# Loading the turned rows of four blocks beside TensorE's turning of the other five

## The diff under test

For blocks 4 to 7 the host gives the core's own 512 rows a second time, turned (k on the partitions), as `adj_turned`. Each is a load of the same shape through the same ring, right behind the block's own load, so the ring carries 68 loads instead of 64. ScalarE and VectorE split `at_hi` and `at_lo` for these blocks straight from the ring slot in SBUF; the slot is free once the last of its four tiles has been split. TensorE turns the own rows of blocks 0 to 3 and 8 only (16 of 32 column tiles). `plan()` leaves every other step where it was.

```diff
--- before.py
+++ after.py
@@ -55,6 +55,17 @@
 OWN_AT = [0] + [4] * 7 + [0]
 
 
+GIVEN = [4, 5, 6, 7]
+
+
+ARRIVALS = []
+for _b in range(BLOCKS):
+    for _load in range(FIRST_LOAD[_b], FIRST_LOAD[_b + 1]):
+        ARRIVALS.append(("adj", _load))
+        if _b in GIVEN and _load == FIRST_LOAD[_b] + OWN_AT[_b]:
+            ARRIVALS.append(("turned", _b))
+
+
 PIECE_TABLE = []
 for _load in range(LOADS):
     _size = LOAD // 2 if _load == 0 else LOAD // 4 if _load == LOADS - 1 else LOAD
@@ -107,6 +118,11 @@
     return c < FIRST_CHUNK[1] and (c == 0 or x_group(c) != x_group(c - 1))
 
 
+def turned_through(kt):
+
+    return sum(block_of_kt(k) not in GIVEN for k in range(kt + 1))
+
+
 def plan():
 
     beside = {name: {} for name in ("turn", "evict", "copy_y", "turn_y", "scale", "high", "low", "second")}
@@ -118,7 +134,8 @@
         after, tiles = FIRST_CHUNK[b + 1], WIDTHS[b] // P
         own = CHUNKS_THROUGH[own_load(b)]
         for j in range(tiles):
-            add("turn", own + j, FIRST_KT[b] + j)
+            if b not in GIVEN:
+                add("turn", own + j, FIRST_KT[b] + j)
             add("evict", own + j + 3, FIRST_KT[b] + j)
         if b == LAST:
             continue
@@ -135,7 +152,7 @@
     return beside
 
 
-def heat_layernorm(nc, x, adj, evals, t, out):
+def heat_layernorm(nc, x, adj, adj_turned, evals, t, out):
     beside = plan()
 
     with ExitStack() as ctx:
@@ -219,9 +236,17 @@
         rows_ready_act = sem("rows_ready_act")
         rows_ready_dve = sem("rows_ready_dve")
 
+        def place(kind, number):
+            return ARRIVALS.index((kind, number)) % RAW
+
         def raw_chunk(c):
             load, start, size = CHUNK_TABLE[c]
-            return raw[:, load % RAW, start:start + size]
+            return raw[:, place("adj", load), start:start + size]
+
+        def raw_turned(kt):
+            b = block_of_kt(kt)
+            j = kt - FIRST_KT[b]
+            return raw[:, place("turned", b), j * OWN:(j + 1) * OWN]
 
         def x_raw(first, end):
 
@@ -230,6 +255,9 @@
 
         def x_raw_group(g):
             return x_raw(g * XT, (g + 1) * XT)
+
+        def turned_tile(kt):
+            return raw_turned(kt) if block_of_kt(kt) in GIVEN else turn_ps[:, kt % OT]
 
         def split_chunk(parts, c):
             return parts[:, c % SPLIT, :CHUNK_TABLE[c][2]]
@@ -247,8 +275,11 @@
                 return first_loaded[start * 2 // LOAD], 16
             if load == LOADS - 1:
                 return last_loaded[start * 4 // LOAD], 16
-            before = [k for k in range(1, load) if k % RAW == load % RAW]
-            return raw_loaded[load % RAW], 16 * (len(before) + 1)
+            return whole_loaded("adj", load)
+
+        def whole_loaded(kind, number):
+            at = ARRIVALS.index((kind, number))
+            return raw_loaded[at % RAW], 16 * sum(at % RAW == k % RAW for k in range(1, at + 1))
 
         def spectrum(parts, kt):
             b = block_of_kt(kt)
@@ -262,22 +293,33 @@
 
         @block.sync
         def _(sp):
-            for load, start, size in PIECE_TABLE:
-                if (load, start) in X_AHEAD_OF:
-                    k = X_AHEAD_OF.index((load, start))
-                    first, end = X_PIECES[k]
-                    sp.dma_start(x_raw(first, end), x[:, first * C:end * C]).then_inc(x_loaded[k], 16)
-                if RAW - X_SLOTS <= load < RAW:
-
-                    sp.wait_ge(x_lo_ready, (load - (RAW - X_SLOTS) + 1) * XG // X_SLOTS)
-                if load >= RAW and start == 0:
-
-                    sp.wait_ge(a_lo_ready, CHUNKS_THROUGH[load - RAW])
-                    b = block_of_load(load - RAW)
-                    if load - RAW == own_load(b):
-                        sp.wait_ge(turned, FIRST_KT[b + 1])
-                sp.dma_start(raw[:, load % RAW, start:start + size], adj[load][:, start:start + size]
-                             ).then_inc(loaded(load, start)[0], 16)
+            for at, (kind, number) in enumerate(ARRIVALS):
+                if RAW - X_SLOTS <= at < RAW:
+
+                    sp.wait_ge(x_lo_ready, (at - (RAW - X_SLOTS) + 1) * XG // X_SLOTS)
+                if at >= RAW:
+                    gone, left = ARRIVALS[at - RAW]
+                    if gone == "turned":
+
+                        sp.wait_ge(at_lo_ready, FIRST_KT[left + 1])
+                    else:
+
+                        sp.wait_ge(a_lo_ready, CHUNKS_THROUGH[left])
+                        b = block_of_load(left)
+                        if left == own_load(b) and b not in GIVEN:
+                            sp.wait_ge(turned, turned_through(FIRST_KT[b + 1] - 1))
+                if kind == "turned":
+                    sp.dma_start(raw[:, at % RAW], adj_turned[GIVEN.index(number)]).then_inc(whole_loaded(kind, number)[0], 16)
+                    continue
+                for load, start, size in PIECE_TABLE:
+                    if load != number:
+                        continue
+                    if (load, start) in X_AHEAD_OF:
+                        k = X_AHEAD_OF.index((load, start))
+                        first, end = X_PIECES[k]
+                        sp.dma_start(x_raw(first, end), x[:, first * C:end * C]).then_inc(x_loaded[k], 16)
+                    sp.dma_start(raw[:, at % RAW, start:start + size], adj[load][:, start:start + size]
+                                 ).then_inc(loaded(load, start)[0], 16)
 
             sp.wait_ge(rows_ready_dve, OT // 2)
             sp.dma_start(out[:, OT // 2:], out_sb[:, OT // 2:]).then_inc(out_stored, 16)
@@ -310,11 +352,14 @@
                 act.activation(split_chunk(a_hi, c), raw_chunk(c), ACT.Copy).then_inc(a_hi_ready, 1)
 
             def evict_high(kt):
-                act.wait_ge(turned, kt + 1)
+                if block_of_kt(kt) in GIVEN:
+                    act.wait_ge(*whole_loaded("turned", block_of_kt(kt)))
+                else:
+                    act.wait_ge(turned, turned_through(kt))
                 if kt >= TURNED:
 
                     act.wait_ge(second_done, kt - TURNED + 1)
-                act.activation(at_hi[:, kt % TURNED], turn_ps[:, kt % OT], ACT.Copy).then_inc(at_hi_ready, 1)
+                act.activation(at_hi[:, kt % TURNED], turned_tile(kt), ACT.Copy).then_inc(at_hi_ready, 1)
 
             def copy_y(b):
                 act.wait_ge(chunk_done, FIRST_CHUNK[b + 1])
@@ -384,7 +429,7 @@
 
             def evict_low(kt):
                 dve.wait_ge(at_hi_ready, kt + 1)
-                dve.tensor_tensor(at_lo[:, kt % TURNED], turn_ps[:, kt % OT], at_hi[:, kt % TURNED].bitcast(F32),
+                dve.tensor_tensor(at_lo[:, kt % TURNED], turned_tile(kt), at_hi[:, kt % TURNED].bitcast(F32),
                                   ALU.subtract).then_inc(at_lo_ready, 1)
 
             def scale_y(b):
@@ -485,7 +530,7 @@
                 for u in range(OT):
                     start = u * WIDTHS[b] + j * P
                     last = pe.transpose(turn_ps[:, kt % OT, u * P:(u + 1) * P],
-                                        raw[:, own_load(b) % RAW, start:start + P], ident[:])
+                                        raw[:, place("adj", own_load(b)), start:start + P], ident[:])
                 last.then_inc(turned, 1)
 
             def turn_y(b):
@@ -543,6 +588,7 @@
         return nc.dram_tensor(name, shape, F32, kind=kind).ap()
 
     heat_layernorm(nc, dram("x", [P, NT * C], "ExternalInput"), dram("adj", [LOADS, P, LOAD], "ExternalInput"),
+                   dram("adj_turned", [len(GIVEN), P, LOAD], "ExternalInput"),
                    dram("evals", [P, KT], "ExternalInput"), dram("t", [P, 1], "ExternalInput"),
                    dram("out", [P, OT, C], "ExternalOutput"))
     return nc
@@ -567,6 +613,10 @@
             blocked = blocked.reshape(NT // tiles, P, LOAD)
             for load in range(FIRST_LOAD[b], FIRST_LOAD[b + 1]):
                 loads[load] = blocked[group_of_load(load)]
-        given.append({"x": np.ascontiguousarray(mine), "adj": loads, "evals": evals_by_tile, "t": t_everywhere})
+        turned = np.zeros((len(GIVEN), P, LOAD), adj.dtype)
+        for i, b in enumerate(GIVEN):
+            own = rows[:OWN, STARTS[b]:STARTS[b] + WIDTHS[b]].reshape(OWN, WIDTHS[b] // P, P)
+            turned[i, :, :OWN * WIDTHS[b] // P] = own.transpose(2, 1, 0).reshape(P, -1)
+        given.append({"x": np.ascontiguousarray(mine), "adj": loads, "adj_turned": turned, "evals": evals_by_tile, "t": t_everywhere})
     results = run_bass_kernel_spmd(build_program(), given, core_ids=list(range(CORES))).results
     return np.concatenate([r["out"].transpose(1, 0, 2).reshape(OWN, C) for r in results])
```

## The computation

```python
# x: 4096 x 128, adj: 4096 x 4096, evals: 4096, t: 1, all float32
coefs = jnp.exp(-evals * jnp.clip(t[0], 1e-08, None))[:, None]
x_spec = jnp.einsum('nk,nc->kc', adj, x)
out = jnp.einsum('nk,kc->nc', adj, coefs * x_spec)
x = _layernorm(x + out, axis=-1)   # no scale or shift, eps 1e-5
```

## The kernel as it stood

| | |
|---|---|
| median of 3 runs | 245.88 us (245.46 to 246.06) |
| the profiled execution | 245.36 us, span 243.8 us on its slowest core |
| spans of the 8 cores | 241.6 to 243.8 us |
| PE busy | 228.2 us, 94% of the span |
| PE weight loads | 190.2 us, 78% |
| DVE busy | 186.6 us, 77% |
| ACT busy | 161.8 us, 66% |
| queue of the ring loads | 69.34 MB, 85.1% of 16 DMA engines' span |
| share of the chain that ended last: PE | 92% (transposes of the own rows 6%) |

### Profiler output for the unedited kernel

The page is one execution under the profiler, slowest core; times in us unless marked ns, Lnnn a source line. Parts: engine busy times, 40 slices in busy tenths (PEclk is TensorE's granted clock), DMA queues, the critical chain, the costliest instruction groups (busy, mean ns, idle before and its releaser), DMA issues.

```text
span 243.8 us, 3910 instructions; the slowest of 8 cores (241.6 to 243.8 us)
## 1 busy us (share of the span) xinstructions
PE 228.2 (94%) x1152; PEld 190.2 (78%) x1152; DVE 186.6 (77%) x205; ACT 161.8 (66%) x200; POOL 0.7 (0%) x6
## 2 busy tenths in 40 slices
PE   4099999999999999999999999999999999999991
PEld 2099977788778888888888888888888888889960
DVE  1065998777999898989698977996699669996314
ACT  3364887658786977688386876867398458955212
POOL 1000000000000000000000000000000000000000
PEclk9999999999999999999999999999999999999999
DMA  5999999999999999999999999999999999500001
GB/s 77 230 386 327 344 345 332 358 332 336 348 337 359 329 344 333 343 343 319 348 343 341 336 355 325 354 344 339 344 343 323 332 315 311 218 1 3 0 0 44
DMA packets 10819, 69.73 MB, mean 286 GB/s; under 512 B 1456, under 2 KB 1712, under 8 KB 2736
## 3 DMA queue, kind: packets, MB, share of 16 engines
q1 hardware_dynamic: 10368, 69.34, 85.1%
q10 hardware_dynamic: 432, 0.15, 0.2%
HBM read 69.22 MB, written 0.26 MB: 285 GB/s over the span
## 4 chain that ended last, share of the span: by engine, by line
PE 92%; DMA 3%; ACT 1%; DVE 1%; issue 1%; ACTq 0%; DVEq 0%
PE y_ps L466 25%; PE y_ps L462 25%; PE y_ps L463 24%; PE turn_ps L487 6%; DMA t_sb<-t 3%; PE o_ps L504 3%; PE o_ps L508 3%; PE o_ps L505 3%; PE yt_ps L519 2%; PE yt_ps L497 2%; ACT L344 1%; PE o_ps L474 0%; DVE stats L429 0%; PE turn_ps L536 0%; ACT a_hi L310 0%
## 5 line engine op out<-in xcount | busy, mean ns | idle before, releaser
L382 DVE TENSOR_TENSOR a_lo<-raw,a_hi 128x1024 fp32r<-128x1024 f32 (+1 forms) x131 | 151.7, 1196 | 26.9 <-ACT a_hi L310 26.3
L310 ACT ACTIVATE a_hi<-raw 128x1024 fp32r<-128x1024 f32 (+1 forms) x131 | 129.3, 1032 | 32.9 <-DMA raw<-adj 24.2
L462 PE MATMUL y_ps<-a_hi,x_hi 128*128 128x512 f32 (+1 forms) x288 | 106.5, 376 | 7.6 <-ACT a_hi L310 7.6
L463 PE MATMUL y_ps<-a_hi,x_lo 128*128 128x512 f32 (+1 forms) x288 | 104.5, 369 | 0.0
L466 PE MATMUL y_ps<-a_lo,x_hi 128*128 128x512 f32 (+1 forms) x288 | 81.0, 370 | 0.2
L462 PEld LDWEIGHTS y_ps<-a_hi,x_hi 128*128 128x128 f32 x288 | 55.2, 192 | 17.0 <-issue 8.2
L463 PEld LDWEIGHTS y_ps<-a_hi,x_lo 128*128 128x128 f32 x288 | 55.2, 192 | 8.9
L466 PEld LDWEIGHTS y_ps<-a_lo,x_hi 128*128 128x128 f32 x288 | 51.0, 190 | 11.1 <-issue 2.2
L387 DVE TENSOR_TENSOR at_lo<-turn_ps,at_hi 128x512 fp32r<-128x512 f32 x32 | 21.9, 684 | 0.0
L317 ACT ACTIVATE at_hi<-turn_ps 128x512 fp32r<-128x512 f32 x32 | 18.6, 580 | 1.2 <-PE turn_ps L487 1.2
L487 PE MATMUL turn_ps<-ident,raw 128*128 128x128 f32 x128 | 19.2, 272 | 0.0
(11 more groups left out here) (36 smaller groups left out, 46.4 us busy)
## 6 DMA issues: line engine op xcount, KB each, us to landing
raw<-adj SPq DMA_DIRECT2D x62, 1024.0 KB, 23.0
raw<-adj SPq DMA_DIRECT2D x2, 512.0 KB, 9.7
raw<-x SPq DMA_DIRECT2D x1, 1024.0 KB, 14.6
raw<-adj SPq DMA_DIRECT2D x4, 256.0 KB, 20.7
raw<-x SPq DMA_DIRECT2D x1, 768.0 KB, 11.0
raw<-x SPq DMA_DIRECT2D x1, 256.0 KB, 3.3
out<-y_sb ACTq DMA_DIRECT2D x1, 128.0 KB, 1.7
out<-y_sb SPq DMA_DIRECT2D x1, 128.0 KB, 2.0
```

Source lines behind the costliest of these rows:

```text
L310: act.activation(split_chunk(a_hi, c), raw_chunk(c), ACT.Copy).then_inc(a_hi_ready, 1)
L382: dve.tensor_tensor(split_chunk(a_lo, c), raw_chunk(c), split_chunk(a_hi, c).bitcast(F32), ALU.subtract).then_inc(a_lo_ready, 1)
L462: pe.matmul(y, x_hi[:, n], hi[:, columns], start=c == FIRST_CHUNK[b] and i == 0, stop=False)
L463: pe.matmul(y, x_lo[:, n], hi[:, columns], start=False, stop=False)
```

## A guess before measuring

TensorE and DMA were both taken as full; the saved turns would go into waits for loads, then VectorE's backlog would make s_hi 1.1 us late: 245.88 + 1.1 = 247.0 us, range 244.0 to 249.8.

## Measured

The edit cost 0.67% of the run time.

| | before | the change |
|---|---|---|
| median of 6 runs | 245.97 us (245.46 to 246.23) | 247.22 us (246.12 to 248.88) |
| spans of the cores, profiled execution | 241.6 to 243.8 us | 242.6 to 244.6 us |
| PE busy on its slowest core | 228.2 us | 223.3 us |
| queue of the ring loads | 69.34 MB, 85.1% | 73.54 MB, 89.8% |

The ratio is 1.0067, 95% interval 1.0046 to 1.0088: slower by 0.7%. TensorE has less to do and the kernel takes longer; its runs also lie further apart than before. The profiled execution of the change took 246.12 us, the fastest of its six, and that of the kernel before 245.36 us: the traces account for 0.8 of the 1.25 us.

The account below looks back on a forecast made before the run.

Parts of the forecast that it names:

- Removed: 16 turns, 7.5 us of TensorE: On TensorE, 16 of 32 turns go; a chunk takes 1.36 us without one, 1.83 with: 16 x 0.47 = 7.5 us less.
- Added: four loads, 12.4 us of DMA: In the core's full DMA stream, four more loads of 1.05 MB and 3.09 us each add 12.4 us.
- The lead of the loads is used up, and TensorE's gain goes into waits: Blocks 6 and 7: load 57 lands at 207.6 us instead of 195.2, so TensorE's gain is spent waiting.
- VectorE's row of work behind load 60 sets the end, 1.1 us late: Block 7's end: VectorE's backlog of 14.2 us ends at 232.1, s_hi at 232.7, 1.1 us late for TensorE.
- one stream speed: Ring loads: DMA full at 339 GB/s, each load 3.09 us; landing 2 to 3 us earlier could give about 244 us.
- The granted clock: On TensorE, gaps could cost it granted clock, taking the time up to 250 us; no separate chance given.

## Review

### Why the prediction's time was right, and where its way to it was wrong

The prediction was 247.0 us, slightly slower, and 247.22 us was measured. Loads are counted here from 0 to 63 without the turned ones; load 57 is the first behind block 7's turned load, and loads 60 to 63 are those of the last block. Step by step:

**Removed: 16 turns, 7.5 us of TensorE.** Right in size. With the turns gone and nothing loaded in their place the kernel took 240.10 us against 247.49 beside it, 7.4 us less.

**Added: four loads, 12.4 us of DMA.** Right: the last load landed at 225.9 us instead of 213.8 on the profiled execution's slowest core, 12.1 us later.

**The lead of the loads is used up, and TensorE's gain goes into waits.** Right, and this is the main cause of the outcome: the loads land so much later that TensorE stands and waits for them, and what it saves ahead of such a wait is lost. Call a load's lead the time from its landing to the end of TensorE's products of its first chunk; in no trace was it under 3.3 us, and about 3.4 us is the least in the wide blocks. Before, load 57 had a lead of 13.1 us; in the change it landed at 206.7 us instead of 195.0 (207.6 was predicted) and its products ended at 210.1 instead of 208.1, a lead of 3.4 us. TensorE had 5.5 us less to do by then and was 2.0 us later.

Where the gain went is seen on core 2 in how late TensorE is against the kernel before. At load 40 it was 1.4 us early, by the turns of block 4; at load 41, behind block 5's turned load, 1.0 us late; at load 48 0.7 us early, at load 49 2.5 us late; at load 57 2.0 us late. So the waits began at block 5 and not only in blocks 6 and 7, and on this core next to nothing was left to wait for at load 57 (0.1 us). Behind it the turns of block 7 came back (0.1 us late at load 61), and 0.9 us was lost again ahead of load 62, as told below. That the prediction let TensorE want load 57 at 206.3 us before is a small misreading (206.27 is the start of the last product before it, which ended at 206.72) and changes nothing in the sum.

That it is the lead that counts was tried with bytes and turns kept equal: beside a kernel before of 246.94 us, with blocks 6 and 7 alone given turned the kernel took 245.30 us (ratio 0.9917), and with blocks 1 and 2 alone, whose loads 9 and 17 had a lead of only 4.4 and 4.5 us before, 253.22 us (1.0225).

**VectorE's row of work behind load 60 sets the end, 1.1 us late.** This step failed, though its size came out. The prediction let VectorE's backlog end at 232.1 us with the scaling of block 7, and so the high part `s_hi` come 1.1 us late for TensorE's second products. VectorE ended it at 230.84 us, and `s_hi` was ready at 231.62, just when TensorE would have come to it at the old pace (231.6); TensorE came to it only at 232.38:

```profile
230.16 0.68 DVE L444 TENSOR_TENSOR s_sb<-yt_ps,coef 128x512 f32<-128x512 f32 x1
...
230.99 0.63 ACT L376 ACTIVATE s_hi<-s_sb 128x512 fp32r<-128x512 f32 x1 [1.82 <-DVE s_sb L444]
...
232.38 0.40 PE L549 MATMUL o_ps<-at_hi,s_hi 128*128 128x512 f32 x1
```

(These are lines of the change's timeline, core 2.) VectorE's row began 0.5 us sooner than predicted, as load 60 landed at 216.1 us and not at 216.8, and took 13.5 us and not 14.2: VectorE starts the operations of a backlog closer together than they take. One low part of 1.22 us and four half ones of 0.69 took 3.63 us in a row, where the durations add to 3.98. What was last instead, on this core, is ScalarE's order (same timeline):

```profile
223.11 1.06 ACT L352 ACTIVATE a_hi<-raw 128x1024 fp32r<-128x1024 f32 x1 [0.71 <-DMA raw<-adj]
...
224.60 1.56 ACT L352 ACTIVATE a_hi<-raw 128x1024 fp32r<-128x1024 f32 x2
...
226.07 0.57 ACT L369 ACTIVATE y_sb<-y_ps 128x512 f32<-128x512 f32 x1
...
226.89 0.63 PE L542 MATMUL yt_ps<-ident,y_sb 128*128 128x128 f32 x4 [0.67 <-ACT y_sb L369]
```

Load 62 landed at 223.0 us, 11.7 later than before. ScalarE then had its two chunks to split, an eviction and the first piece of load 63 before it came, in program order, to the copy `y_sb` at 226.07. Before, it had made this copy long ahead of its use:

```profile
220.14 0.58 ACT L324 ACTIVATE y_sb<-y_ps 128x512 f32<-128x512 f32 x1
```

TensorE stood 0.67 us for the copy, and no wait as long came behind it. The first products of load 61 ended 0.1 us later than before, those of load 62 1.0 us, and the span 0.8 us. So what set the end on core 2 is again the landing of a late load, through ScalarE's order, and not VectorE's work. Four other cores waited 0.2 to 0.6 us for this copy, three not at all. That the sum came out at 247.0 is in this step luck: 1.1 us was counted for an engine that was not last, and 0.8 us came from another wait. Luck is also in the 0.2 us between forecast and median: the profiled execution, the fastest of six, accounts for 0.8 of the 1.25 us, and the rest is not traced.

**What the prediction did not have: the ring slot.** A turned load holds its slot from its landing to the last of its four splits, five loads later, and SyncE issues in order. With the turned loads cut to 64 of 2048 columns but their slots kept, the kernel took 245.22 us against 246.94, 1.7 us less, where taking the slots away too gave 7.4 us on another chip (240.10 against 247.49). On the mean of the cores' spans the two are 3.9 and 7.4 us. In the change itself this is not the cost: the DMA share stayed at 0.97 to 1.02 in each window of 10 us from 100 to 220 us, and the last load is late by what four loads take. There SyncE waits as long for these slots (waiting instruction, what ended it, us in total, times, longest),

```profile
SPq L304 <- DVE at_lo L432: 61.0, 3, 20.8
```

but the megabytes of the turned loads keep the DMA engines busy meanwhile. So the slot alone takes half of the gain or more, and in the change the bytes fill the pauses that the slot makes: the two do not add up. With the turned loads two loads later, the slot held for less time, the kernel took 251.47 us and the change beside it 251.25: no difference, though another wait, for the copy `y_sb`, had grown meanwhile.

**The size of the outcome hangs on the chip.** The same change took 251.25 us against 247.49 (ratio 1.0154) on another chip, where its last load landed 3.9 us later than on the first. The forecast took one stream speed for given. The four loads alone, read by nobody and with TensorE turning everything, took 254.08 us beside a kernel before of 246.94 (ratio 1.0266) on a third chip with a stream of like speed. By these two the turns taken away return 1.1% of the 3% that they are worth (2.8 of 7.4 us; 3.4 us by the medians, 1.7 by the mean of the cores' spans), a comparison across chips and thus only rough. What stands behind the last wait fits it: of all the turns only those of block 7, 1.9 us, stand behind load 57.

**The granted clock.** The prediction held it possible that gaps on TensorE cost it clock, up to 250 us. In the profiled change four cores had 3.4 us at 1.2 GHz ahead of load 57, and there it only shortened the wait for that load. Where it fell at load 57 itself, it did cost time at the end: on core 4 load 58's products came 1.4 us later behind load 57's than on the cores without it, and with the four loads alone the slowest core had 6.8 us at the lower clock there.

The Trainium skill, HBM Reference, section Specifications (TRN2), gives an effective 358 GB/s for each core of a pair; in these traces the stream ran at 339 GB/s before and at 316 to 346 in the change's windows of 10 us from 100 to 220 us, below that figure and in either kernel as full as it got. The Trainium skill, Perfetto Trace Analysis, section Optimization Strategy, says of gaps that come back on the engine that should be full that they can mean too few buffers for the next tile; with the turned loads cut to 64 columns the trace of the slowest core agrees: the DMA fell to 68% and 91% busy at the turned slots of two successive blocks.

### What to carry to other kernels

When one engine's work is traded for bytes in a stream that is already full, the price is not the bytes' time but that time less the lead which the stream has at that point: compare, load by load, the landing with the end of the first use, and find the least that the pipe needs. Trade only where the lead is long; here two blocks late in the kernel gained 0.8% and two early ones lost 2.3%, with the same bytes. Of the work taken away count only what stands behind the last wait: 1.9 of 7.4 us here. And count how long the new buffer is held in the ring: one that lands long before its use stops the loads behind it even if it is almost empty.

### What the runs showed of the hardware

- Chips differ in how fast the stream of loads runs, and the kernel's slack decides whether that is seen. Up to load 25 all kernels but the one with blocks 1 and 2 given are the same: it landed at 93.7 and 93.9 us on the chip of the result and at 94.9 to 95.7 us on the two others (means of eight cores). Between two chips the last load of the change landed 3.9 us later (224.2 and 228.1 us, means of eight cores), and the change took 247.22 and 251.25 us while the kernel before took 245.97 and 247.49.
- Behind gaps of TensorE the granted clock could fall for a short time, which it did not on any core of the kernel before between 20 and 230 us. Not each gap did it: behind a wait of 1.77 us on core 2 at 153.4 us it stayed at 1.00. In the change TensorE waited 2.10 us ahead of its first product of load 49, at 181.29; the windows around it on core 2:

```profile
176.00:180.00 4.00, 3.19 (x15) 2.30 (x13) 2.19 (x3) 0.63 (x1) 0.00 (x0) 1.00 1.01 320
180.00:184.00 4.00, 2.55 (x7) 1.82 (x8) 2.36 (x2) 3.06 (x4) 0.00 (x0) 0.83 0.99 328
184.00:188.00 4.00, 4.00 (x15) 3.17 (x14) 3.04 (x3) 2.80 (x4) 0.00 (x0) 0.74 0.99 365
188.00:192.00 4.00, 4.00 (x19) 3.33 (x18) 3.93 (x4) 2.81 (x5) 0.00 (x0) 1.00 1.01 330
```

  The means 0.83 and 0.74 are a stretch of 3.4 us in all at the lower level, 1.2 GHz, after which it was back at 2.4 GHz: (0.17 + 0.26) x 4 us x 2. By an estimate from that it takes 1.7 us of TensorE's time at that point. Here it did not reach the end, as load 57's landing sets TensorE's pace again: the products of its first chunk took 0.1 to 1.3 us longer than the usual 1.36 us, waits included, on cores 0, 2, 3 and 7, which had such a stretch before, and 2.4 to 3.3 us longer on the others. The spans do not tell the two apart: 242.6, 244.6, 242.9 and 242.9 us with it, 242.8, 244.1 and 243.9 us on cores 1, 5 and 6 without.
- Where the clock fell behind the wait for load 57 it reached the end: with the four loads running and nobody reading them, TensorE needed 23.6 us from there to the last load's first products on the core with 6.8 us at the lower level, and 22.1 us on the five cores without.
- VectorE's operations in a backlog start closer together than they take: low parts of 1.22 us (128 x 1024) start 1.13 us apart, the next operation starts 0.60 us behind one of 0.68 us (128 x 512).
